# New orders for all five engine programs of a two-FFN-and-recurrence block, and routers loaded in one run per partition

### What is the reference?

```python
def _leaf_probs(gate):                      # gate: (tokens, 255), a binary tree of depth 8
    lp = jnp.ones((BT, M))                  # M = 256 leaves
    for level in range(DEPTH):
        n = 2 ** level
        g = gate[:, n - 1:2 * n - 1]
        f = jnp.stack([1.0 - g, g], axis=-1)
        lp = lp * jnp.broadcast_to(f[..., None], (BT, n, 2, M // (2 * n))).reshape(BT, M)
    return lp

def ffn(x):                                 # per token, d = 512
    gate = sigmoid((x @ Wq.T) @ routers.T)  # 512 -> 512 -> 255
    return (_leaf_probs(gate) @ leaf_values) @ Wout_w.T + Wout_b

def recurrence(x):
    r, i = sigmoid(x @ Wa + ba), sigmoid(x @ Wx + bx)
    at = sigmoid(Lam) * exp(-r * log(8))
    bt = sqrt(1 - at * at) * (i * x)
    return scan(y[t] = at[t] * y[t-1] + bt[t])   # along the sequence

x = x + 0.5 * ffn(layernorm(x))
x = x + recurrence(layernorm(x))
x = x + 0.5 * ffn(layernorm(x))
```

### What was edited?

TensorE's list takes in the setup work as well and is put in a new order, the other programs are reordered to go with it, and helpers that handled all four (or two) chunks of a group are split into one call for each chunk. The 19 idle matmuls are left out and the 5 at the start become 8. The request for the scales of the gates is split into two entries of the list (peaks, scales). The loads go wq half 0, routers, x group 0, wq half 1, and so on, with x group 4 between w_x and w_a; the routers are loaded into one run per partition, W1's products are 255 columns wide, and the 256th column of W1 is filled with zeros by VectorE at the start.

```diff
-    WARM_UP, KEEP_WARM = 5, 19
+    WARM_UP = 8
...
-    ORDER = [("logits1", 0, 0), ("leaves1", 0, 0), ("leaves1", 0, 1), ("ffn1", 0, 0), ("ffn1", 0, 1), ("peaks", 0),
-             ("rows1", 1, 0), ("rows1", 1, 1), ("rows1", 1, 2), ("rows1", 1, 3), ("logits1", 1, 0), ("logits1", 1, 1),
-             ("rows2", 0, 0), ("rows2", 0, 1), ("rows2", 0, 2), ("rows2", 0, 3), ("pair", 0), ("r", 0, 1),
-             ("leaves1", 1, 0), ("leaves1", 1, 1), ("ffn1", 1, 0), ("ffn1", 1, 1), ("ffn1", 1, 2), ("ffn1", 1, 3),
...
-             ("i", 4, 0), ("i", 4, 1), ("ffn3", 1, 0), ("r", 4, 2), ("i", 4, 2), ("r", 4, 3), ("ffn3", 1, 1),
-             ("i", 4, 3), ("y", 3, 0), ("y", 3, 1), ("y", 3, 2), ("ffn3", 1, 2), ("y", 3, 3), ("logits3", 2, 0),
-             ("logits3", 2, 1), ("ffn3", 1, 3), ("leaves3", 2, 0), ("leaves3", 2, 1), ("ffn3", 2, 0), ("rows3", 3, 0),
-             ("rows3", 3, 1), ("ffn3", 2, 1), ("rows3", 3, 2), ("y", 4, 0), ("y", 4, 1), ("rows3", 3, 3),
-             ("ffn3", 2, 2), ("logits3", 3, 0), ("logits3", 3, 1), ("rows3", 4, 0), ("ffn3", 2, 3), ("rows3", 4, 1),
-             ("rows3", 4, 2), ("leaves3", 3, 0), ("rows3", 4, 3), ("leaves3", 3, 1), ("logits3", 4, 0),
...
+    ORDER = [("busy", WARM_UP), ("w1", 0), ("w1", 1), ("rows0", 0), ("rows0", 1), ("w2", 0, 0), ("peak1", 0),
+             ("w2", 0, 1), ("w2", 0, 2), ("scale1", 0), ("w2", 0, 3), ("w2", 1, 0), ("w2", 1, 1), ("w2", 1, 2),
+             ("w2", 1, 3), ("tile0", 0), ("peak2", 0), ("tile0", 1), ("scale2", 0), ("rows1", 1, 0), ("rows1", 1, 1),
+             ("rows1", 1, 2), ("leaves1", 0, 0), ("leaves1", 0, 1), ("rows1", 1, 3), ("ffn1", 0, 0), ("ffn1", 0, 1),
+             ("peaks", 0), ("scales", 0), ("logits1", 1, 0), ("logits1", 1, 1), ("rows2", 0, 0), ("rows2", 0, 1),
+             ("rows2", 0, 2), ("rows2", 0, 3), ("rows1", 2, 0), ("rows1", 2, 1), ("rows1", 2, 2), ("rows1", 2, 3),
+             ("pair", 0), ("leaves1", 1, 0), ("leaves1", 1, 1), ("r", 0, 1), ("ffn1", 1, 0), ("ffn1", 1, 1),
+             ("ffn1", 1, 2), ("ffn1", 1, 3), ("logits1", 2, 0), ("logits1", 2, 1), ("r", 0, 2), ("i", 0, 1),
+             ("i", 0, 2), ("r", 0, 3), ("leaves1", 2, 0), ("leaves1", 2, 1), ("i", 0, 3), ("ffn1", 2, 0),
+             ("ffn1", 2, 1), ("ffn1", 2, 2), ("ffn1", 2, 3), ("pair", 1), ("r", 1, 1), ("r", 1, 2), ("r", 1, 3),
...
+             ("logits3", 2, 0), ("logits3", 2, 1), ("ffn3", 1, 0), ("ffn3", 1, 1), ("ffn3", 1, 2), ("leaves3", 2, 0),
+             ("ffn3", 1, 3), ("leaves3", 2, 1), ("rows3", 3, 0), ("rows3", 3, 1), ("rows3", 3, 2), ("rows3", 3, 3),
+             ("ffn3", 2, 0), ("y", 4, 0), ("y", 4, 1), ("ffn3", 2, 1), ("logits3", 3, 0), ("logits3", 3, 1),
+             ("rows3", 4, 0), ("rows3", 4, 1), ("rows3", 4, 2), ("ffn3", 2, 2), ("ffn3", 2, 3), ("rows3", 4, 3),
+             ("leaves3", 3, 0), ("leaves3", 3, 1), ("logits3", 4, 0), ("ffn3", 3, 0), ("ffn3", 3, 1), ("ffn3", 3, 2),
+             ("leaves3", 4, 0), ("leaves3", 4, 1), ("ffn3", 3, 3), ("ffn3", 4, 0), ("ffn3", 4, 1)]
+
+    TAKES = {"pair": 2, ("tile0", 1): 0, **dict.fromkeys(("busy", "w1", "rows0", "w2", "peak1", "scale1", "peak2", "scale2",
+                                                        "scales"), 0)}
     BANKS, taken = {}, 0
     for what, g, *part in ORDER:
...
         wq_s, wout_t = norm[3], norm[2]
-        routers_t, leaves_t = (root[:, 2 * i:2 * i + 2, :].rearrange("p a n -> p (a n)")
-                               .rearrange("p (k n) -> p k n", k=KD) for i in range(2))
+        routers_t = (root[:, 0:2, :].rearrange("p a n -> p (a n)")[:, 0:KD * NODES]
+                     .rearrange("p (k n) -> p k n", k=KD))
+        leaves_t = root[:, 2:4, :].rearrange("p a n -> p (a n)").rearrange("p (k n) -> p k n", k=KD)
         wa_s, wx_s = decay, state
         w2_s = cols2[1][:, 0:KL * D].rearrange("p (k d) -> p k d", k=KL)
         bias_row = cols2[1][0:1, KL * D:(KL + 1) * D]
...
         @block.sync
         def _(sp):
-            sp.dma_start(routers_t[:, :, 0:NODES], routers).then_inc(loaded_routers, 16)
-            for h in range(2):
+
+            def load_routers():
+                sp.dma_start(routers_t[:, :, :], routers).then_inc(loaded_routers, 16)
+
+            def load_wq(h):
                 sp.dma_start(wq_s[:, 2 * h:2 * h + 2, :], w_q[:, 2 * h:2 * h + 2, :]).then_inc(loaded_wq[h], 16)
-                if h == 0:
-                    sp.dma_start(resid[:, rows(0), :], x_t[:, rows(0), :]).then_inc(loaded_x[0], 16)
-            sp.dma_start(leaves_t[:, :, :], leaf_values).then_inc(loaded_leaves, 16)
-            for h in range(2):
+
+            def load_leaves():
+                sp.dma_start(leaves_t[:, :, :], leaf_values).then_inc(loaded_leaves, 16)
+
+            def load_wout(h):
                 sp.dma_start(wout_t[:, 2 * h:2 * h + 2, :], w_out[:, 2 * h:2 * h + 2, :]).then_inc(loaded_wout[h], 16)
 
             def load(g):
                 sp.dma_start(resid[:, rows(g), :], x_t[:, rows(g), :]).then_inc(loaded_x[g], 16)
 
-            def load_gates():
+            def load_wx():
                 sp.dma_start(wx_s[:, :, :], w_x).then_inc(loaded_wx, 16)
+
+            def load_wa():
                 sp.dma_start(wa_s[:, :, :], w_a).then_inc(loaded_wa, 16)
 
             def move_squares(n, g):
...
                 sp.dma_start(out_t[:, t:t + n, :], resid[:, t:t + n, :]).then_inc(stored, 16)
 
+            load_wq(0)
+            load_routers()
+            load(0)
+            load_wq(1)
+            load_wout(1)
+            load_leaves()
+            load_wout(0)
             load(1)
             load(2)
-            load_gates()
+            load_wx()
             load(4)
+            load_wa()
             load(3)
             move_squares(2, 1)
             move_squares(1, 3)
...
             row_scales(1, 1)
             for t in range(4):
                 normalise_row(1, 1, t)
+            row_scales(1, 2)
             row_scales(2, 0)
-            row_scales(1, 2)
             row_shift(2, 0)
-            normalise_row(1, 2, 0)
-            normalise_row(1, 2, 1)
-            columns_lo(2, 0)
-            row_scales(1, 3)
-            normalise_row(1, 2, 2)
-            normalise_row(1, 2, 3)
+            for t in range(4):
+                normalise_row(1, 2, t)
+            for t in range(4):
+                columns_lo(2, 0, t)
...
+            def columns_hi(n, g, k):
+
+                if k == 0:
+                    parts_free(act, n, g)
+                    act.wait_ge(moved[n], moves(n, g))
+                nc.scalar.activation(split_view(nh[n][:, k, :], g), by_token(columns_of(n, g), g, k), ACT.Copy)\
+                  .then_inc(n_hi[n], 1)
+
+            def rows_hi(n, g, k):
+                if k == 0:
+                    parts_free(act, n, g)
+                bank = BANKS[f"rows{n}", g][k]
+                split_hi(rows_t[n], KD * DIRECT[n].index(g) + k + 1, bank, g, nh[n][:, k, :], n_hi[n])
+                if n in copied:
+
+                    nc.scalar.activation(by_token(columns_of(n, g), g, k), split_view(psum[:, bank, :], g),
+                                         ACT.Copy).then_inc(copied[n], 1)
...
             sign_w2()
             tanh_1(0, 0)
             w2_hi()
-            leaves1_hi(0)
+            leaves1_hi(0, 0)
+            leaves1_hi(0, 1)
+            for t in range(3):
+                rows_hi(1, 1, t)
             wx_peak()
             wa_peak()
-            rows_hi(1, 1)
+            rows_hi(1, 1, 3)
             gate_weights_hi(0)
+            gate_weights_hi(1)
             norm_row(2, 0, 0)
-            gate_weights_hi(1)
             norm_row(2, 0, 1)
...
-            nc.vector.memset(routers_t[:, :, NODES:LEAVES], 0.0).then_inc(routers_padded, 1)
+            nc.vector.memset(w1h[:, :, NODES:LEAVES], 0.0)
+            nc.vector.memset(w1l[:, :, NODES:LEAVES], 0.0).then_inc(w1_padded, 1)
             link(nc.vector.memset(sign_row[:, :], 1.0))
...
             w1_peak()
             first_rows_lo(0)
+            first_rows_lo(1)
             w1_scale()
-            first_rows_lo(1)
+            for t in range(4):
+                row_stats(1, 1, t)
             w1_lo()
+            row_moments(1, 1)
+            row_stats(1, 2, 0)
             combine_w2(0)
-            for t in range(4):
-                row_stats(1, 1, t)
             combine_w2(1)
-            row_stats(1, 2, 0)
+            row_stats(1, 2, 1)
             w2_scale()
             tree_1(0)
-            row_moments(1, 1)
-            row_stats(1, 2, 1)
+            w2_lo()
+            leaves1_lo(0, 0)
             row_stats(1, 2, 2)
-            w2_lo()
-            leaves1_lo(0)
+            leaves1_lo(0, 1)
+            rows1_lo(1, 0)
+            rows1_lo(1, 1)
+            row_stats(1, 2, 3)
+            rows1_lo(1, 2)
+            row_moments(1, 2)
             add_ffn1(0, 0)
+            add_ffn1(0, 1)
             row_stats(2, 0, 0)
-            add_ffn1(0, 1)
             row_stats(2, 0, 1)
```

(239 more changed lines are left out.)

506 lines of the change are left out of this document (212 added, 294 removed), and 22 rows, old and new, of the table ORDER.

### What does the profiler show before the change?

The page is one execution under the profiler, slowest core; times in us unless marked ns, Lnnn a source line. Parts: engine busy times, 40 slices in busy tenths (PEclk is TensorE's granted clock), DMA queues, the critical chain, the costliest instruction groups (busy, mean ns, idle before and its releaser), DMA issues.

```text
span 248.8 us, 3980 instructions; the slowest of 8 cores (244.7 to 248.8 us)
## 1 busy us (share of the span) xinstructions
PE 224.6 (90%) x1366; PEld 145.7 (59%) x1366; DVE 195.0 (78%) x476; ACT 167.9 (67%) x275; POOL 92.5 (37%) x127
## 2 busy tenths in 40 slices
PE   4199997699999999999998999999999996796994
PEld 4186384686478544765444674445857774475851
DVE  3025878898998996774899999999798999873674
ACT  6002136397686967986975679997899997665520
POOL 1052008558234075606634242857042072072400
PEclk9999999799999999999999999999999999799799
DMA  5999970000003470042030343610505220022206
GB/s 83 222 303 308 350 256 0 0 3 0 1 3 55 115 162 11 0 108 64 0 84 1 87 72 98 135 37 17 154 0 110 62 84 1 0 93 78 84 3 253
DMA packets 11205, 21.75 MB, mean 87 GB/s; under 512 B 1073, under 2 KB 3121, under 8 KB 10930
## 3 DMA queue, kind: packets, MB, share of 16 engines
q1 hardware_dynamic: 11040, 21.50, 31.8%
q10 hardware_dynamic: 146, 0.01, 0.1%
HBM read 9.44 MB, written 4.19 MB: 55 GB/s over the span
## 4 chain that ended last, share of the span: by engine, by line
PE 63%; DVE 19%; ACT 8%; DMA 4%; issue 3%; POOL 0%; SPq 0%; DVEq 0%; ACTq 0%
PE psum L1368 32%; PE psum L1374 16%; DMA norm<-in_w_q 4%; PE psum L1316 4%; DVE state L934 4%; DVE stats L828 3%; PE psum L1473 3%; PE psum L1465 3%; PE psum L1427 3%; ACT norm L532 2%; PE psum L1350 2%; DVE state L927 2%; DVE resid L838 2%; ACT gate L514 1%; DVE prob L873 1%
## 5 line engine op out<-in xcount | busy, mean ns | idle before, releaser
L828 DVE BATCH_NORM_STATS2 stats<-resid 128x6 f32<-128x512 f32 x48 | 31.1, 676 | 9.6 <-DMA resid<-in_x 9.5
L532 ACT ACTIVATE norm<-resid,shift,rstd 128x512 f32<-128x512 f32 x32 | 28.2, 929 | 8.7 <-POOL shift L357 8.6
L347 POOL TENSOR_SCALAR var_eps<-moments 128x4 f32<-128x4 f32 (+1 forms) x15 | 3.6, 239 | 72.0 <-DVE moments L833 71.7
L384 POOL TENSOR_TENSOR n2l<-cols,n2h 128x512 f16<-128x512 f32 (+1 forms) x20 | 20.1, 1035 | 25.0 <-ACT n2h L540 21.9
L1368 PE MATMUL psum<-n2h,wxh 128*128 128x512 f16 (+1 forms) x80 | 25.8, 337 | 0.0
L1368 PE MATMUL psum<-n2h,wxl 128*128 128x512 f16 (+1 forms) x80 | 25.8, 336 | 0.0
L1368 PE MATMUL psum<-n2h,wah 128*128 128x512 f16 (+1 forms) x80 | 25.5, 337 | 0.3 <-ACT n2h L468 0.3
L1368 PE MATMUL psum<-n2h,wal 128*128 128x512 f16 (+1 forms) x80 | 25.4, 336 | 0.0
L474 ACT ACTIVATE tanh_r<-psum,columns_s,scales 128x512 f32<-128x512 f32 (+1 forms) x20 | 13.6, 686 | 12.7 <-PE psum L1374 12.7
L384 POOL TENSOR_TENSOR n3l<-norm,n3h 128x512 f16<-128x512 f32 (+1 forms) x12 | 15.2, 1295 | 17.6 <-ACT n3h L540 17.6
L934 DVE TENSOR_TENSOR_SCAN state<-decay,carry,state 128x512 f32<-128x512 f32 (+1 forms) x16 | 19.8, 1260 | 0.1
(11 more groups left out here) (148 smaller groups left out, 585.1 us busy)
## 6 DMA issues: line engine op xcount, KB each, us to landing
out_x<-resid SPq DMA_DIRECT2D x7, 512.0 KB, 2.8
resid<-in_x SPq DMA_DIRECT2D x3, 1024.0 KB, 18.1
cols<-squares_b SPq DMA_DIRECT2D x12, 256.0 KB, 4.5
norm<-squares SPq DMA_DIRECT2D x12, 256.0 KB, 4.8
norm<-in_w_q SPq DMA_DIRECT2D x2, 512.0 KB, 11.0
resid<-in_x SPq DMA_DIRECT2D x2, 512.0 KB, 15.2
norm<-in_w_out SPq DMA_DIRECT2D x2, 512.0 KB, 12.6
state<-in_w_x SPq DMA_DIRECT2D x1, 1024.0 KB, 19.9
```

Source lines behind the costliest of these rows:

```text
L384: nc.gpsimd.tensor_tensor(split_view(nl[n][:, k, :], g), by_token(columns_of(n, g), g, k), split_view(nh[n][:, k, :], g), ALU.subtract).th ...
L532: nc.scalar.activation(to, of, ACT.Identity, bias=shift[n][:, at:at + 1], scale=rstd[n][:, at:at + 1]).then_inc(normed[n], 1)
L828: nc.vector.bn_stats(stats[n][:, at, :], resid[:, at, :]).then_inc(stat[n], 1)
```

### How long did it take before?

| | us |
|---|---|
| median of the timed runs | 250.06 (249.8 to 250.32) |
| the profiled execution's own time | 250.58 |
| span of its slowest core | 248.8 |
| spans of the eight cores | 244.7 to 248.8 |
| TensorE busy | 224.6 (90%) |
| VectorE busy | 195.0 (78%) |
| ScalarE busy | 167.9 (67%) |
| GpSimd busy | 92.5 (37%) |
| TensorE in the chain that ended last | 63% |
| HBM read | 9.44 MB |

### What was predicted before the run?

Three stretches were bound differently: slow weight loads, TensorE's wait for gate scales, then TensorE itself, nearly always busy until 206 us. Gains 3 + 1.5 + 2 = 6.5 us, less 1 us of VectorE waits: 250.1 - 5.5 = 244.6 us, range 240.5 to 249.

### Did it help?

The kernel now needs 4.2% more time.

| | before | after |
|---|---|---|
| median of the timed runs, us | 249.7 | 260.5 |
| ratio to before (95% interval) | | 1.042 (1.040 to 1.045) |
| profiled execution, us | 250.6 | 258.8 |
| spans of the eight cores, us | 244.7 to 248.8 | 254.1 to 256.9 |
| TensorE / VectorE / ScalarE / GpSimd busy, us | 224.6 / 195.0 / 167.9 / 92.5 | 221.7 / 204.3 / 167.7 / 99.8 |

The change makes the kernel 10.8 us slower; 244.6 us had been forecast. VectorE is 9.3 us busier with nearly the same work, GpSimd 7.3 us.

A forecast was written before the change was run, and what follows sets the result against it.

The forecast's parts named there:

- The order can win nothing there, and an early start is handed through.: From 120 to 206 us TensorE is busy 84.61 of 86 us; reordering gains nothing there, earlier starts pass through.
- New orders on VectorE should cost 1 us in fresh waits.: VectorE, busy 80.74 of the 86 us from 120 to 206 us: its new orders add 1 us of waits.
- The products start 3 us earlier.: Kernel start: routers loaded as one run per partition; half the slow start goes, so products and all behind gain 3 us.
- the prediction's own rival: Slow start is memory's own and stays, clock falls without idle matmuls, VectorE delays TensorE 3 us mid-kernel: 252 us.
- Of 3.4 us some 1.5 is left.: Between 34.4 and 46.3 us: three of group 1's four transposes fill TensorE's wait; ScalarE's casts leave 1.5 us won.
- the first two terms: The 3 us from products starting earlier and the 1.5 us from moving group 1's transposes ahead of the gates' scales.
- The idle matmuls themselves cost nothing, since the wait stays.: Between 34.4 and 46.3 us TensorE runs 4.5 us of idle matmuls; these were said to cost nothing.
- Holding three output tiles back wins 2 us.: From 206 to 220 us: three output tiles held back fill TensorE's wait for group 2's tree, winning 2 us.

### Why was the prediction wrong?

**The cause of the slowdown.** Half of the loss is the new order of the last 100 us, and the largest piece of that which a run isolates is that four scans of VectorE now run beside subtractions of GpSimd where TensorE waits for them. On one chip the kernel before took 250.1 us, the changed one 260.5 us, and the changed one with the old order from 157 us to the end 255.2 us. So 5.3 of the 10.4 us come from that part alone. In the 50 us from 157 us on TensorE was busy 49.45 us before, 42.23 us in the changed kernel and 48.94 us with that part put back. The four scans beside the four subtractions took 2.07 us each, where they take about 1.25 us alone. Starting the subtractions later, by moving four activations on ScalarE and nothing else, gave 257.7 us: 2.8 us. With the subtractions cut to 32 of 512 tokens the four scans took 4.80 us in place of 8.28, and the span of a core at full clock was 4.0 us shorter (on another chip, and with that work left out). The collision is not new, it has moved: in the kernel before, three scans of group 2 took 5.34 us beside such subtractions, while TensorE had other work (20.00 busy of 20 us). In the changed kernel those of group 3 are the stretched ones, and TensorE waits for them.

The Trainium skill, page "SBUF — State Buffer", section "Who interferes with whom", says that a VectorE instruction with two inputs in SBUF contends with a GpSimd instruction that reads SBUF. The trace agrees: the scan reads decay and state, the subtractions started at 197.50 us, the scans at 197.95, and both sides were stretched (1.9 us a subtraction against 1.2). Neither side was held up for the whole of the other's instruction: one after the other a scan and a subtraction would be 2.45 us, and together they took about 2.07.

**"The order can win nothing there, and an early start is handed through."** This step failed. TensorE's 84.61 busy of 86 us from 120 to 206 us meant that there was nothing to win, and it was read as if there were nothing to lose. It was full because the old order had put work of a third kind (three output tiles of the second FFN, 1.3 us each) into the waits for the tanh of group 4 and the scans of group 3. The new order takes them out, and waits of 2.3 and 2.2 us appear. The stretched scans are in both of these waits, but they are not all of it. With the tiles still held back, the rest of the stretch from 157 to 207 us in the old order and the scans at 1.27 us each, TensorE stood idle for 5.2 of the 50 us; with the tiles and the row moments of group 4 in their old places as well, for 1.1. No run parts the tiles from the moments.

**"New orders on VectorE should cost 1 us in fresh waits."** This is the term that was mis-sized most. From 157 to 207 us TensorE's idle time grew from 0.55 to 7.8 us, and from 62 to 157 us from 1.5 to 5.3 us: 11 us where 1 was counted. Durations were taken from rows as if they belonged to the operation; VectorE's busy time rose from 195.0 to 204.3 us and GpSimd's from 92.5 to 99.8 us with nearly the same operations. If each operation of VectorE is measured against the shortest of its own shape in the same trace (slowest core, shapes that occur three times or more), those that ran beside one of GpSimd's are 11.8 us over it in the kernel before and 20.6 us in the changed one (about 15 with the old order put back from 157 us on), and all others 3.9 and 5.0 us. So nearly all of the 9.3 us is work of VectorE beside work of GpSimd; the scans are 1.7 us of it. A second instance: the row moments of group 4, moved behind a scan, let GpSimd's three small operations for the row scales run under the scans, at 1.07, 1.10 and 1.60 us in place of 0.19, 0.19 and 0.70, and ScalarE stood still for 3.0 us until the shift came.

**"The products start 3 us earlier."** Too large. They start 1.4 us earlier (8.97 against 10.33 us, medians of eight cores that spread over 3 to 4 us; 9.6 us on a second chip). The first 6.4 us of the traffic move 75 GB/s, against 83 before: the slow start is not made of the routers' short pieces, as the prediction's own rival had it (the start is the memory's own and stays). The second slice is faster, 299 against 222 GB/s. The order of the loads was changed as well, and no run tells the two apart.

**"Of 3.4 us some 1.5 is left."** This was said of the transposes of group 1, moved ahead of the gates' scales, and it is about right up to the logits. The logits of group 1 start 3.2 us earlier (44.9 against 48.1 us, medians), the first two terms taken together, for 4.5 forecast; 1.4 of that are the earlier products, and 1.8 are left for this term.

**"The idle matmuls themselves cost nothing, since the wait stays."** It was meant that leaving them out neither wins nor loses; it lost a little. From 34 to 45 us TensorE was busy 7.6 to 8.5 us on the eight cores before and 5.3 to 6.1 us after, and from 45 to 52 us its mean granted clock was then 0.52 to 0.76 of full speed against 0.76 to 0.87. On the slowest core it was 0.52, which is 1.2 GHz nearly all the way. With 11 idle matmuls put into the wait it was busy 7.9 to 8.5 us on the four cores at full clock, and the clock was 0.76 to 0.78; the first FFN's output of group 1 came 1.1 us earlier (two cores, another chip). At the end 1.2 us was measured, which two chips can differ by for one kernel, so the price of this step at the end is not settled. Of the 3.2 us won at the logits, 0.6 is left one FFN later in the changed kernel (with the transposes of group 2, 1.7 us, done ahead by then).

**"Holding three output tiles back wins 2 us."** TensorE's wait for the tree of group 2 fell from 2.5 to 0.7 us, as forecast. But on all eight cores a wait of 2.0 to 2.1 us for the tree of group 3 appears (at 239 us on the slowest core), where the kernel before has none. And the tiles, 3.9 us of work, were taken from other waits, which was not counted. It is the same mistake as the one on the stretch from 120 to 206 us.

**What stays open.** With the old order put back from 157 us on, 5.1 us remain. On the slowest core of that kernel (a span of 253.3 us) and of the kernel before (248.8 us), at the moments when TensorE has the same products done, the first is 3.0 us ahead at 80 us, 0.5 behind at 88 us, 2.2 behind at 105 us, 3.5 at 120 us, 3.2 at 158 us and 3.9 at the end of the products. So the remainder arises for the most part between 80 and 120 us. There TensorE waits 2.2 us for a tree of VectorE (at 80 us), 1.3 us for a subtraction of GpSimd (at 106 us) and 0.8 us for the next tree (at 117 us), where the kernel before waits for none of them. Four subtractions of GpSimd just ahead of 106 us took 1.6 us each on the mean, against 1.2 alone, so a second collision may be in it. No run isolates these waits.

### What carries over to other kernels?

A stretch with a busy bottleneck has nothing to win and everything to lose: before its order is changed, look at which work fills which wait, and count a tile moved into one wait as taken from another. When GpSimd and VectorE both read two operands from SBUF, put their long operations side by side only where no engine waits for them (the kernel before hid such a collision behind 20 us of TensorE's work), and compare the busy time of each engine before and after: the same operations with more busy microseconds point to a collision, and the mean per operation shows where. Idle work that fills a wait may be holding the clock for what follows, so look at the granted clock of the next window, on every core, before leaving it out.

### What did the hardware show that was not expected?

- A scan of 128x512 f32 takes 1.26 us, and up to 2.2 us beside GpSimd's subtractions of 128x512; one scan beside subtractions of 128x256 took 1.24 us and another 1.69, so not every overlap costs. The small operations of GpSimd suffer more in proportion (0.19 to 1.07 us).
- The read rate of the first 6.4 us, 75 to 83 GB/s on a core, did not follow the size of the pieces: 1020 bytes or one run of 4080 bytes (with the order of the loads changed as well).
